# Two of eight drive products of a selective scan move to GpSimd, their operand spread by DMA

**Trace summary.** One profiled execution on the slowest core, in us unless ns is written; L12 is line 12 of the kernel. 1 busy time (PEld: TensorE's weight loads), 2 busy tenths in 40 slices (PEclk: granted clock), 3 DMA queues, 4 the chain that ended last, 5 costly groups with the idle time before them and its releaser, 6 DMA issues. The chain is left out here.

```text
span 275.5 us, 3356 instructions; the slowest of 8 cores (269.3 to 275.5 us)
## 1 busy us (share of the span) xinstructions
PE 248.6 (90%) x1033; PEld 96.5 (35%) x1033; DVE 232.0 (84%) x329; ACT 130.6 (47%) x215; POOL 133.2 (48%) x73
## 2 busy tenths in 40 slices
PE   7799999899988999999999999999959995888790
PEld 3442233433233333432343334233412342233450
DVE  2552478497998999999999999999999998879994
ACT  1362603311793687439834784369521343121840
POOL 3000300026559768965886679665935651472101
PEclk9958999558999999999999999999986999599997
DMA  5994000000000000000000000000000000000002
GB/s 143 269 313 157 2 0 1 0 0 0 1 2 0 0 0 2 0 2 2 0 0 0 0 2 1 0 2 0 1 0 2 0 1 0 2 0 0 0 4 57
DMA packets 4841, 6.68 MB, mean 24 GB/s; under 512 B 2292, under 2 KB 2420, under 8 KB 4824
## 3 DMA queue, kind: packets, MB, share of 16 engines
q1 hardware_dynamic: 4000, 5.47, 6.8%
q10 hardware_dynamic: 824, 1.00, 1.3%
HBM read 6.07 MB, written 0.39 MB: 23 GB/s over the span
## 5 line engine op out<-in xcount | busy, mean ns | idle before, releaser
L430 ACT ACTIVATE psum<-psum,a_neg 128x512 f32<-128x512 f32 x96 | 60.2, 659 | 78.2 <-PE psum L559 76.8
L305 POOL TENSOR_TENSOR front<-states,c_all 128x1024 f32<-128x1024 f32 x23 | 54.1, 2355 | 58.9 <-DVE stat L964 26.9
L559 PE MATMUL psum<-delta,pick 32*128 32x512 f32 x192 | 78.2, 654 | 0.0
L559 PE MATMUL psum<-du,pick 32*128 32x512 f32 x192 | 67.5, 667 | 9.3 <-DVE states L988 8.4
L305 POOL TENSOR_TENSOR front<-gamma,c_all 128x1024 f32<-128x1024 f32 x24 | 56.5, 2353 | 26.2 <-DVE gamma L1005 21.6
L988 DVE TENSOR_TENSOR states<-psum,b_all 128x1024 f32<-128x1024 f32 x48 | 58.0, 1207 | 7.3 <-PE psum L559 5.8
L1005 DVE TENSOR_TENSOR_SCAN states<-psum,states 128x512 f32<-128x512 f32 x48 | 57.8, 1247 | 2.3 <-ACT psum L430 2.3
L1005 DVE TENSOR_TENSOR_SCAN gamma<-psum,gamma,states 128x512 f32<-128x512 f32 x32 | 39.2, 1268 | 0.0
L559 PEld LDWEIGHTS psum<-delta,pick 32*128 32x128 f32 x192 | 25.3, 188 | 31.8 <-issue 29.8
L559 PEld LDWEIGHTS psum<-du,pick 32*128 32x128 f32 x192 | 25.6, 193 | 21.3 <-issue 19.5
L559 PE MATMUL psum<-zeros 128*128 128x512 f32 x60 | 32.7, 652 | 0.0
(11 more groups left out here) (129 smaller groups left out, 248.0 us busy)
## 6 DMA issues: line engine op xcount, KB each, us to landing
gamma<-in_gamma_t SPq DMA_DIRECT2D x8, 512.0 KB, 13.8
ssm_weights<-in_pack_ssm ACTq DMA_DIRECT2D x1, 708.0 KB, 12.4
front<-in_first SPq DMA_DIRECT2D x1, 504.0 KB, 5.6
ffn_weights<-in_pack_ffn SPq DMA_DIRECT2D x1, 360.0 KB, 13.2
out<-x_rms SPq DMA_DIRECT2D x1, 256.0 KB, 2.7
mix_weights<-in_pack_mix ACTq DMA_DIRECT2D x1, 128.5 KB, 10.2
resid<-in_txt ACTq DMA_DIRECT2D x1, 128.0 KB, 8.5
out<-x_rms SPq DMA_DIRECT2D x1, 128.0 KB, 2.8
```

What stands on the lines that cost most here:

```text
L305: g_.tensor_tensor(y_part[:, J % 4, :, :], h[d][:, 2 * j:2 * j + 2, :], c_all[:, u % 2, :].rearrange("p (o t) -> p o t", o=1).to_broadcast ...
L430: a.activation(o[:, :], o[:, :], ACT.Exp, scale=a_neg[:, n:n + 1]).then_inc(decay_done, 1)
L559: return t_.matmul(o, lhsT, rhs, start=start, stop=stop, **kw)
```

**Old kernel.**

- time, median of 3 runs: 275.5 us (274.66 to 275.8)
- the profiled execution's own time: 277.25 us
- its span (slowest core): 275.5 us; the cores 269.3 to 275.5 us
- TensorE (PE): 248.6 us busy, 90%
- VectorE (DVE): 232.0 us, 84%
- ScalarE (ACT): 130.6 us, 47%
- GpSimd (POOL): 133.2 us, 48%

**Reference program.**

```python
delta = jax.nn.softplus(dt @ dt_w.T + dt_b)
A = -jnp.exp(A_log)
dA = jnp.exp(jnp.einsum('bld,dn->lbdn', delta, A))
dBu = jnp.einsum('bld,bln,bld->lbdn', delta, Bm, xc)
def step(h, inp):
    a, b = inp
    h = a * h + b
    return (h, h)
_, hs = jax.lax.scan(step, h0, (dA, dBu))
y = jnp.einsum('lbdn,bln->bld', hs, Cm) + xc * Dp
```

**Patch.** For pairs 4 and 7 of a unit (in the last unit only 4) TensorE no longer spreads U and VectorE no longer makes the drive. The SyncE queue copies the 8 rows of U of each tile from SBUF to SBUF, each row to 16 partitions, into a new tile, and GpSimd multiplies that by B in place: pair 4's behind the C product of pair 1, pair 7's behind the next unit's delta product U, which follows the C product of pair 4. The scans of these pairs read the new tile. Waits on drives count only the products that VectorE still makes.

```diff
+        u_drive = sb("u_drive", [P, 2, 2, CH])
+        def pool_pairs(u):
+            return (4, 7) if u < NU - 1 else (4,)
+        def by_pool(J):
+            return J % PAIRS in pool_pairs(J // PAIRS)
+        def own(J):
+            return sum(not by_pool(k) for k in range(J))
...
+            def spread_u(u):
+                for slot, j in enumerate(pool_pairs(u)):
+                    sp.wait_ge(du_done, u + 1)
+                    at_least(sp, scanned, 2 * pair(u - 1, j) + 2)
+                    for i in range(2):
+                        k = 2 * j + i
+                        o = 32 * (k % NSTRIP) + 8 * (k // NSTRIP)
+                        sp.dma_start(u_drive[:, slot, i, :],
+                                     du[o:o + 8, u % 2, :].rearrange("p (o t) -> p o t", o=1).to_broadcast([8, NS, CH]))\
+                            .then_inc(u_in[slot], 16)
+            for u in range(NU):
+                spread_u(u)
...
             def delta_x(u):
...
-                at_least(pool, du_mm, 2 * pair(u - 1, 0))
+                at_least(pool, du_mm, 2 * own(pair(u - 1, 0)))
+                for slot in range(2):
+                    at_least(pool, u_in[slot], 32 * (u - 1))
...
+            def drive_product(u, slot):
+                pool.wait_ge(u_in[slot], 32 * (u + 1))
+                pool.wait_ge(b_copied, u + 1)
+                o = u_drive[:, slot, :, :]
+                g_.tensor_tensor(o, o, b_all[:, u % 2, :].rearrange("p (o t) -> p o t", o=1).to_broadcast([P, 2, CH]),
+                                 ALU.mult).then_inc(u_driven[slot], 1)
...
                     if j == 4 and u + 1 < NU:
                         delta_x(u + 1)
+                    if j == 1:
+                        drive_product(u, 0)
+                    if j == 4 and len(pool_pairs(u)) > 1:
+                        drive_product(u, 1)
...
             def spread_du(J, i):
-                at_least(pe, drive_done, J)
+                at_least(pe, drive_done, own(J))
...
-                        if J + 3 < END:
+                        if J + 3 < END and not by_pool(J + 3):
                             spread_du(J + 3, i)
...
             def scans(J):
-                    dve.wait_ge(drive_done, J + 1)
+                    if by_pool(J):
+                        slot = pool_pairs(u).index(j)
+                        dve.wait_ge(u_driven[slot], u + 1)
+                        driven = u_drive[:, slot, i, way]
+                    else:
+                        dve.wait_ge(drive_done, own(J) + 1)
+                        driven = drive[:, own(J) % 3, i, way]
...
-                if J + 1 < END:
+                if J + 1 < END and not by_pool(J + 1):
                     products(J + 1)
```

More of the change, by code:

```diff
@@ L192, in build @@
         decay_done, drive_done = sem("decay_done"), sem("drive_done")
+        u_in, u_driven = [[sem(f"{n}{i}") for i in range(2)] for n in ("u_spread", "pool_drive_done")]
         scanned, part_done, state_added = sem("scanned"), sem("c_product"), sem("state_added")
@@ L222, in pair, with own_back @@
             return PAIRS * u + j
+        def pool_pairs(u):
[4 more added lines that the diff above has]
+            return sum(not by_pool(k) for k in range(J))
+        def own_back(J, n):
+            mine = [k for k in range(J) if not by_pool(k)]
+            return mine[-n] if len(mine) >= n else None
         def unit_before(u):
@@ L415, in b_copy @@
                 act.wait_ge(rep_mm, u + 1)
-                at_least(act, drive_done, pair(u - 1, 0))
+                at_least(act, drive_done, own(pair(u - 1, 0)))
+                for slot in range(2):
+                    at_least(act, u_driven[slot], u - 1)
                 a.activation(b_all[:, u % 2, :], SIDE[:, :], ACT.Copy).then_inc(b_copied, 1)
@@ L637, in project @@
                 else:
-                    pe.wait_ge(drive_done, NU * PAIRS)
+                    pe.wait_ge(drive_done, own(NU * PAIRS))
                     o = LAST_OUT
@@ L985, in products @@
                 dve.wait_ge(b_copied, u + 1)
-                dve.wait_ge(du_mm, 2 * J + 2)
-                at_least(dve, scanned, 2 * (J - 2))
-                v.tensor_tensor(drive[:, J % 3, :, :], psum[:, DU_BANK:DU_BANK + 2, :],
+                dve.wait_ge(du_mm, 2 * own(J) + 2)
+                if own_back(J, 3) is not None:
+                    dve.wait_ge(scanned, 2 * own_back(J, 3) + 2)
+                v.tensor_tensor(drive[:, own(J) % 3, :, :], psum[:, DU_BANK:DU_BANK + 2, :],
                                 b_all[:, u % 2, :].rearrange("p (o t) -> p o t", o=1).to_broadcast([P, 2, CH]),
@@ L1002, in scans @@
                         dve.wait_ge(part_done, pair(before, j) + 1)
-                    dve.wait_ge(drive_done, J + 1)
+                    if by_pool(J):
[5 more added lines that the diff above has]
+                        driven = drive[:, own(J) % 3, i, way]
                     dve.wait_ge(decay_done, 2 * J + i + 1)
-                    v.tensor_tensor_scan(o[:, way], bank[DL_BANK + 2 * (J % 2) + i][:, way], drive[:, J % 3, i, way],
+                    v.tensor_tensor_scan(o[:, way], bank[DL_BANK + 2 * (J % 2) + i][:, way], driven,
                                          0.0 if before is None else o[:, end:end + 1], ALU.mult, ALU.add).then_inc(scanned, 1)
```

**Effect.** Run time went down by 2.5%.

The changed kernel takes 268.63 us (median of 4 runs, 267.24 to 269.18) against 275.6 us before: the ratio is 0.9746, interval 0.9702 to 0.979, so 7.0 us or 2.5% are gained. The forecast was 267.0 us, 262.5 to 272.5. Now and then a run falls into a slower state, in which the cores of one die show a lower granted clock; all times and ratios here are those of the other runs.

What follows compares the result with a forecast made beforehand. VectorE was taken to bound the 48-pair loop; moving 11 drives was to gain 9.6 us in four middle units and half of 3.6 us in the outer two, 11.4 us, less about 3 us, giving 267.0 us, range 262.5 to 272.5.

Steps and rivals of the forecast that it cites:

- VectorE sets the pace: In the 48-pair loop VectorE is busy 24.73 of 25 us; TensorE's 24.75 us is partly zero matmuls and waits.
- a TensorE with less slack: Over the loop, TensorE having less slack than before shares a deduction of about 3 us with late GpSimd products.
- The price of a drive on GpSimd: Each of 11 drive products moved to GpSimd costs the same as a C product, 2.355 us.
- GpSimd was to need 26.1 us per unit: Per unit GpSimd needs 26.1 us against VectorE's 27.2 us plus small work, so it fits, at some 95%.
- The copies that spread U cost nothing: Copies start most of a unit ahead on idle DMA engines, so nothing is counted for them.
- The second drive ends a microsecond or two before its scan: The drive behind the next unit's delta product ends only a microsecond or two before scan 7 wants it.
- Four middle units keep most of 2.4 us each: The four middle units of the loop should keep most of 2.4 us each, 9.6 us.
- The first and the last unit keep half of 3.6 us: In the first and last units, where other work fills gaps, perhaps half of their 3.6 us is gained.
- The step that failed: About 3 us off for late GpSimd products holding state matmuls and TensorE's in-order queue, and for TensorE's lesser slack.
- the gain of the units: Middle units plus first and last units together gain 11.4 us, before about 3 us is taken off.

**Why the prediction was right, and where its sum was not.**

The main cause of the measured gain of 7.0 us is that VectorE, the engine that set the pace, lost 11 of its 48 drive products. Two runs show it. With the U matmuls of those pairs left in TensorE's queue and the products still moved, the kernel took 268.68 us, as with the whole change (268.63 us); with only those matmuls left out of the old kernel it took 275.18 us against 274.6 us. TensorE's relief is worth nothing here. The scan loop is six units of eight pairs. Eleven products at 1.05 us, their worth in an undisturbed unit, would be 11.6 us; by the mean length of each unit over the eight cores some 1.8 us of it were lost in the first unit, 1.0 us in the second, 1.6 us in the fifth and 0.2 us in the last, which leaves 7.0 us. The shares of the first and the last are rough, since these two differ by 0.6 to 1.3 us between the cores of one kernel.

Point by point:

- VectorE sets the pace, though TensorE looks as full: right. TensorE was shown busy for 27.09 of 27.10 us in a unit that kept its U matmuls, and the unit was no longer for it (27.05 us). So the time that was taken off for a TensorE with less slack was not needed.
- The price of a drive on GpSimd, taken as that of its product of the states with C (the C product), 2.355 us: right, 2.356 us. GpSimd was to need 26.1 us per unit; it was busy for 26.15 of 27.10 us in the third unit.
- The copies that spread U cost nothing: right. GpSimd was never idle before a drive, and without copies and GpSimd drives the middle units still took 27.05 us. On this the Trainium skill (SBUF — State Buffer, "Who interferes with whom") says that a DMA never contends with a compute engine; the trace agrees, with equal units at a DMA share of 0.34 and of 0.00.
- The second drive ends a microsecond or two before its scan: right, 1.2 us.
- Four middle units keep most of 2.4 us each, together up to 9.6 us: this term was mis-sized. They gave 1.1, 2.1, 2.1 and 0.5 us, 5.9 us before rounding. Where nothing else held, a product was worth 1.05 us (29.15 less 27.05 us, by two), not its 1.207 us, part of which is that an instruction begins some 0.1 us before the one ahead of it ends: in the kernel before, on core 6, a product starts at 173.84 us, takes 1.20 us, and the scan behind it starts at 174.95 us.
- The first and the last unit keep half of 3.6 us, 1.8 us: also too much. In the mean of the cores they gave 0.3 and 0.8 us.
- The second unit, which the prediction had put among those that keep their gain, kept half, because ScalarE's decays came late: VectorE waited 1.02 us where it had not waited before, and as long when copies and GpSimd drives were left out. ScalarE started these decays only 0.59 us sooner than in the kernel before, behind two table loads of 1.28 us each and other work. In the first unit two such waits grew by 2.04 us together on one core, and a third shrank by 0.64 us.
- The fifth unit lost some 1.55 us in one tiny instruction of VectorE, the scale of the mean over 128x4 elements in a norm: 1.72 us instead of 0.17 us, ending with GpSimd's C product (190.29 and 190.25 us). With that C product held until the norm was over, it took 0.17 us, the unit 30.49 instead of 32.02 us, and the kernel 266.03 us, as much as without any copies or drives on GpSimd (266.04 us, both against 274.6 us for the kernel before).
- The step that failed: about 3 us were taken off, in the main for late GpSimd products that would hold TensorE's queue. Nothing of this kind was seen in the loop; the third and the fourth unit are as long with GpSimd busy for 26.1 us of each as without the copies and its drives, when it was busy for 21.2 us. What the new work on GpSimd did cost, 1.55 us in the fifth unit, it cost at VectorE itself.
- That the total came out near is in part luck: the gain of the units was put at 11.4 us and was 7.0 us, stall and all, and the 3 us taken off for something that did not happen hid most of the difference. The sum forecast 8.4 us.

Why a GpSimd product stops so small an instruction is told by the same section of the Trainium skill: VectorE and GpSimd share a pair of SBUF ports, held for a whole instruction, and a VectorE tensor_scalar can run in a mode that needs it. By that rule the scale waits for the end of the product, and the trace agrees, to 0.04 us. That the scale runs in that mode is not shown by itself; that it waits for the C product is, by the run with that product held. That the old kernel has a wait which keeps the next C product out of this norm fits with it, too; the change left the wait where it was and moved another product under it.

**What to carry to other kernels.**

Price a move by what the bounding engine is rid of, one interval from start to start, and find it by stretches: where a second engine is only a microsecond behind, the gain ends there. Work that is added to an engine with room shifts what comes behind it; look which waits of the old order protected something, and whether they still do. When two engines both look full, leave one relief out at a time: here TensorE's busy share did not tell whether it had room.

**What the runs showed of the hardware.**

- A 128x4 scale on VectorE took 1.72 us instead of 0.17 us while a 2.33 us product ran on GpSimd (1.72 to 1.75 us on all eight cores); the reduce just ahead of it, 0.42 us, ran beside the same product at its usual length.
- SBUF-to-SBUF copies that spread 8 rows over 128 partitions are dear for the DMA engines: the SyncE queue went from 5.47 MB at 6.8% of 275.5 us (18.7 us of all 16 engines) to 11.24 MB at 25.5% of 267.0 us (68.1 us), so 5.77 MB took 49.4 us, some 117 GB/s, where that queue's transfers of before moved 292 GB/s. Here it stayed hidden.
- Taking work from TensorE may cost clock. With the U matmuls alone left out, core 6 had a mean granted clock of 0.73 from 152 to 157 us, so part of that stretch was at the lower of its two levels (1.2 instead of 2.4 GHz), after TensorE had been shown busy throughout the 10 us before and then for 4.48 us of those 5; VectorE then waited 0.70 us for ScalarE's copy of B, and the unit took 29.99 instead of 29.15 us. On five of the eight cores one of the two middle units was 0.7 to 0.8 us longer, on none of the kernel before. With the whole change, the middle units on that core stayed at 1.00.
